# Unread identity products on TensorE in the waits between the second attention pass and the experts

**Trace summary.** One profiled execution on the slowest core, in us unless ns is written; L12 is line 12 of the kernel. 1 busy time (PEld: TensorE's weight loads), 2 busy tenths in 40 slices (PEclk: granted clock), 3 DMA queues, 4 the chain that ended last, 5 costly groups with the idle time before them and its releaser, 6 DMA issues.

```text
span 1341.0 us, 28119 instructions
## 1 busy us (share of the span) xinstructions
PE 1243.9 (93%) x12607; PEld 946.5 (71%) x12607; DVE 757.0 (56%) x581; ACT 572.2 (43%) x808; POOL 373.1 (28%) x215
## 2 busy tenths in 40 slices
PE   6999999999999999999999999888999999697875
PEld 6876798787776666677777777677878878484511
DVE  2534779897445776553333333547998989433311
ACT  0230554774334444443334333245877878102100
POOL 5320316464434666654333433300000000000000
PEclk9999989999999999999999999899999999799999
DMA  9497445444233333432233223177776655175897
GB/s 354 168 344 317 166 134 152 138 127 150 102 119 126 126 126 142 151 147 95 95 141 142 94 99 137 48 298 289 288 260 245 218 204 182 66 312 186 333 409 306
DMA packets 56614, 252.67 MB, mean 188 GB/s; under 512 B 6752, under 2 KB 8416, under 8 KB 37936
## 3 DMA queue, kind: packets, MB, share of 16 engines
q1 hardware_dynamic: 49440, 236.93, 47.5%
q10 hardware_dynamic: 6048, 11.01, 2.5%
q0 software_dynamic: 1008, 2.95, 0.6%
HBM read 199.23 MB, written 51.64 MB: 187 GB/s over the span
## 4 chain that ended last, share of the span: by engine, by line
PE 72%; DVE 14%; issue 6%; DMA 3%; SPq 3%; ACT 1%; POOL 0%; DVEq 0%; POOLq 0%; ACTq 0%
PE pk L886 19%; PE pk L627 10%; PE pk L896 9%; PE pk L910 6%; DVE big L1753 6%; PE pk L939 5%; PE pk L927 5%; PE pk L604 4%; PE pk L596 3%; DVE big L1730 2%; PE pk L843 2%; PE pk L922 2%; SPq L451 2%; DMA big<-in_moe 1%; PE pk L583 1%
## 5 line engine op out<-in xcount | busy, mean ns | idle before, releaser
L1730 DVE TENSOR_REDUCE big<-pk 128x4 f32<-128x2048 f32 (+1 forms) x100 | 224.9, 2249 | 248.9 <-PE pk L910 248.8
L1753 DVE TENSOR_TENSOR big<-big 128x2048 f32<-128x2048 f32 x97 | 222.3, 2292 | 30.7 <-ACT big L1359 15.2
L1177 ACT ACTIVATE big<-pk 128x512 f32<-128x512 f32 (+4 forms) x137 | 81.9, 610 | 357.1 <-PE pk L627 132.5
L1340 ACT ACTIVATE big<-pk,cols 128x512 f32<-128x512 f32 (+1 forms) x100 | 68.1, 681 | 200.6 <-PE pk L886 200.6
L527 POOL TENSOR_TENSOR fill_l<-big,fill_h 128x512 fp32r<-128x512 f32 x56 | 105.0, 1879 | 153.4 <-ACT fill_h L1177 153.4
L557 POOL TENSOR_TENSOR key_l<-big,key_h 128x512 fp32r<-128x512 f32 (+1 forms) x100 | 125.2, 1273 | 76.0 <-ACT key_h L1177 76.0
L1359 ACT ACTIVATE big<-pk 128x1536 f32<-128x1536 f32 (+2 forms) x98 | 123.8, 1263 | 0.0
L510 POOL TENSOR_TENSOR rstd<-var,mhalf 128x1 f32<-128x1 f32 x9 | 5.0, 551 | 426.5 <-DVE var L1771 305.7
L939 PE MATMUL pk<-big 128*32 128x128 f32 x3136 | 110.2, 278 | 9.6 <-issue 8.2
L927 PEld LDWEIGHTS pk<-big 32*128 32x128 f32 x3136 | 108.5, 188 | 10.3 <-issue 6.4
L927 PE MATMUL pk<-big 32*128 32x128 f32 x3136 | 109.9, 273 | 5.0 <-issue 4.7
(11 more groups left out here) (325 smaller groups left out, 2290.8 us busy)
## 6 DMA issues: line engine op xcount, KB each, us to landing
big<-in_moe SPq DMA_DIRECT2D x96, 512.0 KB, 13.9
big<-in_ctxT SPq DMA_DIRECT2D x24, 1024.0 KB, 6.9
k_spill<-big SPq DMA_DIRECT2D x24, 1024.0 KB, 4.8
big<-k_spill SPq DMA_DIRECT2D x24, 1024.0 KB, 5.0
big<-v_spill SPq DMA_DIRECT2D x24, 1024.0 KB, 5.4
v_spill<-big SPq DMA_DIRECT2D x10, 1024.0 KB, 4.8
v_spill<-big SPq DMA_DIRECT2D x36, 256.0 KB, 3.4
big<-in_ctxT SPq DMA_DIRECT2D x34, 256.0 KB, 3.1
```

The lines of the kernel that those rows point to most:

```text
L1177: return nc.scalar.activation(dst, src, ACT.Copy)
L1730: V.tensor_reduce(peak[:, b, 4 * g:4 * g + 4], pk[:, 0:4, 0:KEYS[b]], AX, ALU.max).then_inc(max_done, 1)
L1753: V.tensor_tensor(p_sum, p_sum, p_T[T % 2], ALU.add).then_inc(added, 1)
```

**Old kernel.**

- median of 3 runs: 1346.66 us (1340.99 to 1351.55)
- profiled execution, its own time: 1342.85 us
- its span: 1341.0 us
- mean granted TensorE clock: 0.976
- PE / DVE / ACT / POOL busy: 93% / 56% / 43% / 28%
- PE waits for DVE between 1140 and 1260 us, in us: L1688 4.5; L1830 3.4 (two waits); L1773 3.2; L1845 3.2; L1457 1.7 (two); L1802 1.6; L1896 1.3; L1763 0.9

**Reference program.**

```python
# x: 1 x 128 x 512 f32;  ctx: 1 x 12544 x 512 f32;  16 heads
x = x + _L1_xattn_ref(_layernorm(x), ctx, wq, bq, wkv, bkv, wp, bp)
#   ... attn = softmax(q k^T * scale); o = attn @ v
#   out = _qdq(o) @ _qdq(wp).T + bp

x = x + _L1_attn_ref(_layernorm(x), ...)
#   q  = _rmsnorm(x @ wq_a, q_a_ln_w) @ wq_b            # 512 -> 384 -> 16 * 192
#   ckv, k_pe = split(x @ wkv_a)                         # 512 -> 128 + 64
#   kv = _rmsnorm(ckv, kv_a_ln_w) @ wkv_b                # 128 -> 16 * 256
#   attn = softmax(causal(qf kf^T) * scale); out = (attn @ v) @ wo

x = x + _L1_ffn_ref(_layernorm(x), ...)
#   topk_idx, topk_w = _router(x, router_w, e_bias)      # 4 of 32 experts
#   per expert: silu(Xp Wg) * (Xp Wu) @ Wd, combined with the weights
#   + a shared expert
```

**Change tried.** A helper multiplies the 128x128 float32 identity by itself into a bank of PSUM that nobody reads, `n` times. Its calls, in nine places of the executed program, make 52 products (104 MATMUL records), each call ahead of a wait of TensorE. Ahead of the waits for the two halves of the probabilities it is preceded by a wait for the step of VectorE after which the bank is free. No other engine's program changes.

```diff
+            def keep_clock(n, bank):
+                for _ in range(n):
+                    mm(pk[:, bank, 0:P], ident, ident, start=True, stop=True)
...
             m.then_inc(*pe_s.done("den4"))
-
+            keep_clock(12, 5)
             pe.wait_ge(*dve_s["o4"])
             for c in range(KC):
                 m = turn(pk[:, 1, c * P:(c + 1) * P], xn[:, c * P:(c + 1) * P])
             m.then_inc(*pe_s.done("oT4"))
+            keep_clock(2, 5)
             pe.wait_ge(*dve_s["oT4"])
             project(2, R(w["wpT"], KC, D), xT, D, KC).then_inc(*pe_s.done("y4"))
 
             w, t = L1A_W, L1A_T
+            keep_clock(10, 5)
             turn_x(5, 0)
+            keep_clock(2, 5)
             pe.wait_ge(*dve_s["xT5"])
             pe.wait_ge(L["l1a_q"], 64)
             project(2, R(w["kva"], KC, 256), xT, 256, KC).then_inc(*pe_s.done("ckv5"))
...
             m.then_inc(*pe_s.done("kT5"))
+            keep_clock(4, 5)
             pe.wait_ge(L["l1a_k"], 64)
             pe.wait_ge(*dve_s["kT5"])
...
             for k, half in enumerate("ab"):
+                pe.wait_ge(*dve_s["sub5" + half])
+                keep_clock(5, 2 + 2 * k)
                 pe.wait_ge(*dve_s["P5" + half])
                 for i in range(8 * k, 8 * k + 8):
                     m = turn(bank4(2, i), pr[:, i, :])
...
             w, t = MOE_W, MOE_T
+            keep_clock(10, 5)
             turn_x(6, 0)
+            keep_clock(2, 5)
             pe.wait_ge(*dve_s["xT6"])
             pe.wait_ge(L["router"], 48)
             project(1, R(w["router"], KC, NE), xT, NE, KC).then_inc(*pe_s.done("rt6"))
```

**Forecast.** TensorE and VectorE take turns, so every step lies on the path, partly at low clock. Gains at full clock summed to 6.3 us; with 0.3 us of delay allowed, 6 us came off: 1340.5 us, range 1334 to 1347.5.

**Outcome.** Change in run time: -0.56%.

| | before | after |
|---|---|---|
| median of 20 runs | 1346.57 us (1339.96 to 1357.02) | 1339.54 us (1332.62 to 1346.51) |
| ratio of the times | | 0.9944, 95% interval 0.9922 to 0.9967 |
| span of the profiled execution | 1341.0 us | 1337.4 us |
| mean granted TensorE clock | 0.976 | 0.982 |
| PE busy | 1243.9 us | 1252.1 us |

The change makes the kernel 7.0 us faster by the medians, 0.56% by the ratio. Half a per cent of one execution is less than the runs of either kernel spread, so the two traces are best compared by stretches, and not by their spans.

The account below looks back on a forecast made before the run.

Parts of the forecast that it names:

- mechanism: Where TensorE and VectorE take turns: work put into the waits gains the difference between products at low and full clock.
- when the clock is low: Chain: clock at half speed just after the long waits, 0.51 from 1150 to 1160 us, 0.62 to 0.71 in four later stretches.
- what the first twelve products cost: Behind the denominators: clock rises some 3.5 us in, they end after 4.4 us in a 4.49 us wait; 0.3 us delay allowed.
- turn and projection of y4, less 0.3 of delay: y4 projection from 5.63 to about 3.6 us, 2.0 less; the 1.12 us turn gives 0.4; 0.3 us delay allowed.
- ckv5 and ql5: Their 16 records, 5120 columns in 6.26 us, would take about 4.4 at full clock: 1.8 us less.
- second half of the probabilities, values: Second half of the probabilities, 1.97 us, gives 0.9 us; the values behind it give about 0.4.
- turn and router: Turn and router, at clock 0.71, give about 0.8 us.
- whole chain: All terms summed to 6.3 us; with 0.3 us of delay allowed, 6 us were taken off.
- The rule of 0.434 us for a record of 512 columns: Output projection at full clock, 13.90 us for 32 records; used to price the y4 projection at about 3.6 us.
- The gain reaches the end: From 1260 us experts' transfers fill the DMA engines, but begin after y5 and the first expert group, so move with the chain.
- The way to slower that was named: Identity products don't lift the clock, take 0.45 us each and overrun their waits, about 5 us: 1351.5 us; slower by over 1%: 0.03.

**Why the prediction was right.**

Forecast were 1340.5 us with a range of 1334 to 1347.5; measured were 1339.54 us. It was right in its mechanism and near in its terms. Two of its steps were rougher than they read: when the clock is low, and what the first twelve products cost. In what follows the chain is the work from the end of the denominators to the first expert product, and its first stretch ends with the y4 projection.

**Cause of the gain: the granted clock.** In the kernel before, TensorE stood idle for 0.85 to 4.5 us ahead of most steps of the chain, and the products of four stretches (`y4`; `ckv5` and `ql5`; the probabilities' second half with the values; the router) ran wholly or in part at 1.2 GHz instead of 2.4. With the unread products in the waits, these groups ran at the higher level wholly or nearly so. This is shown, and not only argued: with the same number of products of one column each instead of 128, TensorE was busy 5.00 us of 5 and 4.79 of the next 5, its clock stood at 0.54 and 0.50 in them, the y4 projection took 5.21 us instead of 3.70, and the kernel took 1345.16 us, a ratio of 1.001 (0.9983 to 1.0036) to the kernel before. The full products gave 0.9944 (0.9922 to 0.9967). The Trainium skill, page "TensorE: Matmul & The Clock Gate", section "What's actually happening", says that the clock is set by how busy TensorE has recently been. The traces agree in so far as filled waits raised the clock; but in the run with one column 5.00 busy us of 5 went at 0.54, so the busy time that a profile shows does not tell the clock.

**When the clock is low.** The forecast put it at half speed just after the long waits. That was too simple. In the kernel before, the turn of `xn5` came after an idle wait of 3.20 us and ran at full clock (0.66 us; 1.12 at half), and the clock fell in the projection behind it. Of the two halves of the probabilities the first came after 1.78 us and ran at full clock (1.09), the second after 1.66 us and ran at half (1.97):

```profile
1168.71 0.66 PE L583 MATMUL pk<-cst,xn 128*128 128x128 f32 x4 [3.20 <-DVE xn L1773]
...
1212.71 1.09 PE L583 MATMUL pk<-cst,big 128*128 128x128 f32 x8 [1.78 <-DVE big L1830]
```

The sum was not hurt, because it was made from the groups that were long in the trace and not from the lengths of the waits.

**The size of each term.** The forecast took each group's length at full clock from other groups of the same trace.

| term | forecast, us | trace |
|---|---|---|
| turn and projection of y4, less 0.3 of delay | 2.1 | 2.38 |
| ckv5 and ql5 | 1.8 | 1.71 |
| second half of the probabilities, values | 1.3 | 1.41 |
| turn and router | 0.8 | 0.91 |
| whole chain | 6.0 | 6.39 |

The rule of 0.434 us for a record of 512 columns (13.90 us by 32) gave 3.5 us and a little start-up for the y4 projection, and 3.70 was measured. It works because the same instruction's length at both clock levels can be read from traces: eight records of 512 columns took 6.67 us almost wholly at half clock. That the total came so close is in part luck, as the next step shows.

**The first twelve products: one good case was taken for the rule.** The forecast had the clock rise before they end, gave them 4.4 us in a wait of 4.49 and allowed 0.3 us of delay. In the trace of after they took 4.55 us and the turn behind them started 0.06 us after VectorE's end, against 0.05 before: no delay. But with only the first fourteen products kept (these twelve and the two ahead of the y4 projection), the same 24 records ran at half clock and took 5.47 us, and the turn started 0.70 us after VectorE's end. The moment at which the clock falls and rises differs from one execution to the next: in the unchanged 32 products of the denominators, ahead of all this, it left 3.73 us in one trace and 6.10 in another. The Trainium skill says on the same page, "TensorE: Matmul & The Clock Gate", section "What's actually happening", that the same kernel measures different numbers of slow products from run to run. These traces agree. So the first stretch's gain is an average with a spread: with the fourteen products it took 9.70 and 10.64 us, without them 12.08 and 13.12.

**The gain reaches the end.** The forecast held that the experts' transfers, which fill the DMA engines (410 GB/s), start with the chain and so move with it. From the first expert product to the output's store the trace of before has 87.2 us, that of after 88.1, and the four other variants 87.2 to 88.2, so the 6.4 us of the chain were not given back. The 0.8 us that the trace of after has more arose at the last experts: its granted clock was 0.50 from 1318 to 1326 us, after a wait of 2.04 us for weights, and the 32 records of the last gate and up projections took 4.94 us without a wait for data; in the trace of before the clock was full at that place (1.00 from 1326 us on) and half of them waited 1.62 us for data. No run tested whether unread products would help there.

**The way to slower that was named did not come.** It needed products that fail to lift the clock, and overrun their waits. Each half was seen apart. Products of one column failed to lift it, and there the chain was 98.9 us against 98.0. Twice as many full products overran: the chain was 99.6 us and the time 1345.02 us, ratio 0.9997 (0.997 to 1.0025), the clock's gain spent on the overrun.

**What the spans hid.** The two profiled executions differ by 3.6 us, the medians by 7.0, the changed stretch by 6.4. Before the denominators began, in code that no kernel here changed, the six traces spread from 1148.2 to 1157.7 us. The interval of the ratio (3.3 to 7.8 per thousand) holds the 6.4 us; no more precise agreement of time and trace can be claimed.

**What to carry to other kernels.**

Where two engines take turns, read the granted clock by stretch, and price a short idle wait by the same group's length at either clock level; unread products in that wait can be worth the difference. Give them full columns (those of one column gave nothing here) and a bank that is free, and let them end before the wait does: here 52 of them gave 7 us, 104 gave nothing. Not every wait pays: at the four ahead of the keys the clock was full anyway, and that stretch kept its length (34.45 and 34.47 us). When such a change is worth less than the spread of the runs, judge it by the length of the changed stretch, cut at events that both traces have, and by many alternating runs.

**What the runs showed of the hardware that was not expected.**

A float32 product of one column costs TensorE nearly as much time as one of 128: 20 records took 2.29 us with one column and 2.39 us with 128, both at full clock. So busy time in the profile says little about the columns that pass, and a group of such products can be shown as fully busy while the clock falls: the 32 records of the denominators took between 3.73 and 6.10 us in six traces.

The clock can also fall in a wait that the change does not fill. The router's wait is one of them: with twice as many products the clock fell there to 0.50, and the gather behind it took 2.50 us instead of 1.35. In the kernel before and in the one after the gather ran at full clock (1.35 us). And the clock fell behind a filled wait too: in the kernel after, the shared gate behind the router's product took 5.43 us against 3.82 in the kernel without the first fourteen products. That cost the chain nothing, as VectorE's routing ended later.
